# The last attention group of a first query tile, moved behind the head of the second tile

**Profile.** One profiled execution on the slowest core, in us unless ns is written; L12 is line 12 of the kernel. 1 busy time (PEld: TensorE's weight loads), 2 busy tenths in 40 slices (PEclk: granted clock), 3 DMA queues, 4 the chain that ended last, 5 costly groups with the idle time before them and its releaser, 6 DMA issues. The chain is left out here.

```text
span 2139.1 us, 41902 instructions
## 1 busy us (share of the span) xinstructions
PE 1988.4 (93%) x13752; PEld 933.6 (44%) x13752; DVE 1585.6 (74%) x2854; ACT 985.2 (46%) x1680; POOL 443.6 (21%) x434
## 2 busy tenths in 40 slices
PE   3888999999989999999989989999998999999995
PEld 1454344444455433444445533444445553344442
DVE  5887765688787676578877677558887777657888
ACT  3452434555534344455543344355553334345553
POOL 2432000022353200012244300002224320000223
PEclk9999999999989999999999999999998999999998
DMA  4130000011111000001101000001111000000111
GB/s 174 60 120 1 1 1 11 6 54 40 40 51 40 3 1 10 1 20 59 40 30 61 20 2 1 11 1 59 39 40 50 30 12 1 1 10 10 40 36 63
DMA packets 33423, 66.78 MB, mean 31 GB/s; under 512 B 3190, under 2 KB 3324, under 8 KB 32764
## 3 DMA queue, kind: packets, MB, share of 16 engines
q1 hardware_dynamic: 33276, 64.89, 9.1%
HBM read 48.10 MB, written 16.78 MB: 30 GB/s over the span
## 5 line engine op out<-in xcount | busy, mean ns | idle before, releaser
L353 PE MATMUL bank<-wpj,arena 128*128 (+1 forms) x2048 | 490.2, 382 | 9.4 <-DVE arena L1334 7.3
L691 ACT ACTIVATE arena<-bank 128x512 f32<-128x512 f32 (+1 forms) x560 | 321.4, 595 | 351.9 <-PE bank L353 329.7
L353 PE MATMUL bank<-xT,wfc 128*128 (+1 forms) x2048 | 481.8, 379 | 0.0
L353 PE MATMUL bank<-xT,wqkv 128*128 (+1 forms) x1536 | 362.6, 391 | 19.6 <-DVE xT L1085 6.5
L691 ACT ACTIVATE arena<-arena,wn 128x512 f16<-128x512 f32 x256 | 184.8, 722 | 288.1 <-PE bank L353 285.2
L353 PEld LDWEIGHTS bank<-wpj,arena 128*128 128x128 f16 x2048 | 197.1, 98 | 264.8 <-ACT xat L691 20.4
L1334 DVE SCALAR_TENSOR_TENSOR arena<-arena,wn 128x512 f16<-128x512 f32 x256 | 209.0, 817 | 139.6 <-ACT arena L691 133.9
L353 PEld LDWEIGHTS bank<-xT,wfc 128*128 (+1 forms) x2048 | 199.1, 98 | 241.2 <-issue 3.2
L353 PEld LDWEIGHTS bank<-xT,wqkv 128*128 128x128 f16 x1536 | 147.6, 100 | 220.3 <-issue 59.5
L1343 DVE TENSOR_TENSOR arena<-arena 128x512 f32<-128x512 f32 x240 | 212.1, 884 | 0.0
L926 POOL TENSOR_SCALAR arena<-arena 128x512 f16<-128x512 f32 x128 | 81.2, 634 | 507.4 <-ACT arena L691 479.3
(11 more groups left out here) (156 smaller groups left out, 2206.8 us busy)
## 6 DMA issues: line engine op xcount, KB each, us to landing
S<-in_L_attn_x SPq DMA_DIRECT2D x17, 1024.0 KB, 5.3
kvb<-in_L_attn_x SPq DMA_DIRECT2D x64, 256.0 KB, 2.7
out<-xat SPq DMA_DIRECT2D x64, 256.0 KB, 2.1
S<-in_L_attn_w_qkv SPq DMA_DIRECT2D x3, 1024.0 KB, 7.6
S<-in_L_ffn_W_fc SPq DMA_DIRECT2D x3, 1024.0 KB, 4.7
S<-in_L_ffn_W_proj SPq DMA_DIRECT2D x3, 1024.0 KB, 8.1
xat<-in_L_attn_w_out SPq DMA_DIRECT2D x1, 1024.0 KB, 11.9
xat<-in_L_ffn_W_fc SPq DMA_DIRECT2D x1, 1024.0 KB, 4.7
```

The source lines that it names most:

```text
L353: return nc.tensor.matmul(o, lhsT, rhs, start=start, stop=stop, skip_group_check=True, **kw)
L691: return nc.scalar.activation(o, i, f, **kw)
```

**Old kernel.**

| what | value |
|---|---|
| time, median of 3 (lowest to highest) | 2144.94 us (2141.38 to 2146.58) |
| the profiled execution: its time, its span | 2140.87 us, 2139.1 us |
| busy: TensorE, VectorE, ScalarE, GpSimd | 93%, 74%, 46%, 21% |
| TensorE's granted clock, mean of the span | 0.974 |
| the same from 226 to 251.9, 741 to 767, 1256 to 1282 and 1771 to 1797 us | 1.00, 1.00, 1.00, 0.87 |
| one VectorE pass that writes the low half of q (L1146, 128x512) | 691 ns |

**Task.**

```python
def _feature_map(x, rf):
    proj = jnp.einsum('bhnd,fd->bhnf', x, rf) / jnp.sqrt(jnp.float32(NUM_FEATURES))
    norm = jnp.linalg.norm(x, axis=-1, keepdims=True)
    return jnp.exp(proj - norm)
...
q_prime = _feature_map(q, random_features)
k_prime = _feature_map(k, random_features)
kv = jnp.einsum('bhnf,bhnd->bhfd', k_prime, v)
normalizer = jnp.einsum('bhnf,bhf->bhn', q_prime, k_prime.sum(axis=2))
out = jnp.einsum('bhnf,bhfd->bhnd', q_prime, kv)
out = out / (normalizer[..., None] + 1e-06)
out = jnp.transpose(out, (0, 2, 1, 3)).reshape(b, n, HIDDEN)
return jnp.einsum('bnh,oh->bno', out, w_out) + b_out
...
xn = _layernorm(x, axis=-1)
s = _L0_attn_ref(xn, L0_attn_w_qkv, L0_attn_w_out, L0_attn_b_out, L0_attn_random_features)
g = _silu(_L0_ffn_ref(xn, L0_ffn_W_fc, L0_ffn_ln_w, L0_ffn_ln_b, L0_ffn_W_proj))
x = x + s * g
```

**Modification.** The fourth `attend` of the first query tile comes after the features, the transposes of the norms, the first projection and the first subtraction of norms of the second tile. On VectorE the roots, the norm rows and the copy of the norms of the second tile come ahead of the second reciprocals, and the reciprocals, numerator and halves of the last groups come inside the second tile. On ScalarE the first two exponentials of the second tile come ahead of the remaining copies of the first.

```diff
--- before.py
+++ after.py
@@ -496,7 +496,7 @@
                                               ident32[r, r])
                 ins.then_inc(pe_kvt, 1)
 
-            def first_q_tile(b, noff):
+            def first_q_tile(b, noff, noff2):
                 f, q4 = snap(pe, b * FU + 32), snap(pe, 16 * b)
 
                 def fill(d):
@@ -526,9 +526,14 @@
                 minus_norms(3)
                 pe.wait_ge(v_ssb, 8 * b + 6)
                 attend(q4 + 2, f, 2)
-                attend(q4 + 3, f, 3)
+                q_features(snap(pe, b * FU + 40), qkT, 0)
                 pe.wait_ge(a_dn, q4 + 3 + 2)
                 norms_T(4 * b + 1, b)
+                project_T(snap(pe, b * PU + PI[2]), noff2, 0, (0,))
+                pe.wait_ge(v_nt, 4 * b + 1 + 2)
+                settle(pe, pe_own)
+                minus_norms(0)
+                attend(q4 + 3, f, 3)
 
             def q_tile(b, t, noff):
                 n, f = 4 * b + t, snap(pe, b * FU + 32 + 8 * t)
@@ -540,12 +545,14 @@
                     else:
                         out_project(b, TB - 2, d)
 
-                q_features(f, qkT, 0)
-                pe.wait_ge(v_nt, n + 1 + 1)
-                settle(pe, pe_own)
-                minus_norms(0)
+                if t > 1:
+                    q_features(f, qkT, 0)
+                    pe.wait_ge(v_nt, n + 1 + 1)
+                    settle(pe, pe_own)
+                    minus_norms(0)
                 for d in range(KD):
-                    fill(d)
+                    if d or t > 1:
+                        fill(d)
                     if d < KD - 1:
                         q_features(f, qkT, d + 1)
                         minus_norms(d + 1)
@@ -651,7 +658,7 @@
 
                 n0 = snap(pe, b * TB)
                 n3 = snap(pe, b * TB + TB - 1)
-                first_q_tile(b, snap(pe, ((n0 + 1) % SLOTS) * XS))
+                first_q_tile(b, snap(pe, ((n0 + 1) % SLOTS) * XS), snap(pe, ((n0 + 2) % SLOTS) * XS))
                 for t in range(1, TB):
                     q_tile(b, t, snap(pe, ((n0 + t + 1) % SLOTS) * XS) if t < TB - 1 else None)
                 pe.wait_ge(f_free, FU * b + FU + 2)
@@ -760,11 +767,7 @@
                 attention_high(q4, 0, 0)
                 denominators(q4 + 1, 1)
                 exps(3)
-                attention_high(q4 + 1, 0, 1)
                 denominators(q4 + 2, 2)
-                denominators(q4 + 3, 3)
-                attention_high(q4 + 2, 0, 2)
-                attention_high(q4 + 3, 0, 3)
 
             def q_tile(b, t):
                 f, q4 = snap(act, b * FU + 32 + 8 * t), snap(act, 16 * b + 4 * t)
@@ -775,12 +778,19 @@
 
                 exp_q(q4, f, 0)
                 exp_q(q4, f, 1)
+                if t == 1:
+                    attention_high(q4 - 3, 0, 1)
                 high(0)
+                if t == 1:
+                    denominators(q4 - 1, 3)
+                    attention_high(q4 - 2, 0, 2)
                 for d in range(1, KD):
                     exp_q(q4 + d, f, 2 * d)
                     exp_q(q4 + d, f, 2 * d + 1)
                     denominators(q4 + d - 1, d - 1)
                     high(d)
+                    if t == 1 and d == 1:
+                        attention_high(q4 - 1, 0, 3)
                     attention_high(q4 + d - 1, t, d - 1)
                 denominators(q4 + 3, 3)
                 if t < TB - 1:
@@ -1282,18 +1292,14 @@
                 square_low(h4, 3)
                 attention_low(q4, 0, 0)
                 sums_out(8 * b + 5, tbank)
+                roots(8 * b + 5)
+                norm_rows(4 * b + 1, 8 * b + 5)
+                norms_out(4 * b + 1)
                 reciprocals(q4 + 1, 1)
                 numerators(q4 + 1, 1)
-                roots(8 * b + 5)
-                norm_rows(4 * b + 1, 8 * b + 5)
+                reciprocals(q4 + 2, 2)
+                numerators(q4 + 2, 2)
                 attention_low(q4 + 1, 0, 1)
-                reciprocals(q4 + 2, 2)
-                norms_out(4 * b + 1)
-                numerators(q4 + 2, 2)
-                reciprocals(q4 + 3, 3)
-                attention_low(q4 + 2, 0, 2)
-                numerators(q4 + 3, 3)
-                attention_low(q4 + 3, 0, 3)
 
             def q_tile(b, t):
                 q4, h4, r = snap(dve, 16 * b + 4 * t), snap(dve, 32 * b + 20 + 4 * t), snap(dve, 8 * b + 5 + t)
@@ -1308,10 +1314,20 @@
                         square_low(h4, d)
 
                 fill(0)
+                if t == 1:
+                    dve.wait_ge(v_al, q4 - 2)
+                    reciprocals(q4 - 1, 3)
+                    numerators(q4 - 1, 3)
+                    attention_low(q4 - 2, 0, 2)
+                    dve.wait_ge(v_al, q4 - 1)
                 for d in range(KD - 1):
+                    if t == 1 and d == 1:
+                        dve.wait_ge(v_al, q4)
                     reciprocals(q4 + d, d)
                     numerators(q4 + d, d)
                     fill(d + 1)
+                    if t == 1 and d == 0:
+                        attention_low(q4 - 1, 0, 3)
                     attention_low(q4 + d, t, d)
                 reciprocals(q4 + 3, 3)
                 if last:
```

**Forecast.** TensorE, 93% busy, was taken to bound the kernel. Its waits of 5.2 us per row, less 0.6 us that stay, gave 4.6 us per row: 2144.9 - 18.5 = 2126.4 us, range 2121 to 2136.

**Outcome.** Faster: a run takes 1.2% less time than it did.

| what | before | after |
|---|---|---|
| time, median of 4 executions | 2144.82 us | 2118.28 us |
| lowest to highest | 2141.38 to 2146.58 us | 2117.57 to 2120.95 us |
| the profiled execution: time, span | 2140.87, 2139.1 us | 2120.95, 2119.1 us |
| TensorE's granted clock in it | 0.974 | 0.978 |

The ratio after to before is 0.988, 95% interval 0.9863 to 0.9898: 26.5 us less by the medians, 22 to 29 us by the interval. The forecast was 18.5 us less. The two profiled executions lie only 20 us apart: the one of before was faster than the four in the table, the one of after is the slowest of its four.

The account below looks back on a forecast made before the run.

Parts of the forecast that it names:

- The early norms: Before the norms' transposes: roots first on VectorE, norms about 2.4 us earlier, some 0.4 of TensorE's 1.64 us wait stays.
- The norms' copy under the projection: Before the norms' subtraction: the 2.76 us projection covers the copy of the norms, so TensorE's 1.5 us wait goes.
- Exponentials first: Before the next features: ScalarE's exponentials go first, the features find their banks freed, so TensorE's 2.1 us wait goes.
- The sum per row: First to second query tile: 5.2 us of TensorE waits less 0.6 us gives 4.6 us per row, 18.5 us in all.
- a wait of the moved attend: The last attend, now after the subtraction, may wait 0.2 us for the second numerator, done after the norms on VectorE.
- The way to the slower side: Moved VectorE and ScalarE passes delay the second tile: TensorE waits 6 us more per row, 2150 us; slower by over 0.3%: 0.05.
- a standstill was priced at its idle time alone: At the passage, TensorE's removed waits counted as 4.6 us per row, 18.5 us over four rows.

Follow-up runs that it names:

- the second comparison: The kernel after, unchanged, measured again beside the kernel before: 2120.18 us against 2143.03 us, ratio 0.9888 (0.9862 to 0.9913).

**Why the mechanism was forecast rightly and the gain too small.**

The main cause, shown by the traces: TensorE no longer stands three times at the passage from the first to the second query tile. The passage went from 36.3 to 31.4 us in the first three rows and from 36.9 to 31.5 us in the fourth, 145.8 to 125.6 us in all, so 20.2 us of the 26.5 us between the medians. Second traces of both kernels give 146.9 and 125.6 us.

- **The early norms.** The prediction put the norms 2.4 us earlier (238.8 instead of 241.22 us), TensorE's arrival at 238.4 and a remaining wait of 0.4 us. In the kernel after, the transposes started at 237.24 us, with a wait of 0.49 us; as it runs 1.61 us ahead at the sums of squares, that is 238.85 us on before's time axis. Right. With VectorE's old order put back alone, the wait was 2.9 us and the kernel took 2134.1 us.
- **The norms' copy under the projection.** The prediction dropped this 1.5 us wait. In the kernel after, the copy (0.42 us) lies wholly under the projection (2.83 us). Right.
- **Exponentials first.** The prediction dropped the 2.1 us wait for the features' banks. It is gone in the kernel after; with ScalarE's older copies put back ahead of the exponentials it returned as 2.4 us per row and the kernel took 2133.1 us. Right.
- **The sum per row.** The prediction took 5.2 us of waits, less 0.6 us that stay, as 4.6 us; measured were 4.96 us in the first three rows and 5.4 us in the fourth. It allowed 0.2 us in each row for a wait of the moved attend, which came in the fourth row alone. And a wait costs a little more than its idle time: in the first row TensorE's idle time fell by 4.81 us (36.32 - 31.02 against 31.36 - 30.87) and its busy time by another 0.15 us for the same matmuls. Matmuls that follow each other overlap: the features last 0.82 us, but the next matmuls begin 0.66 us after the features' start when nothing waits. In all, the passages gave 1.7 us more than the 18.5 us forecast.
- **The way to the slower side.** The moved VectorE and ScalarE work might have starved the second tile. It did not: in the first row TensorE's only wait in the whole passage is the 0.5 us, and VectorE and ScalarE have idle time again before the tile ends.
- **The step that failed: a standstill was priced at its idle time alone.** The term that was mis-sized is the 4.6 us per row, 18.5 us in all, which has nothing for the clock in the first three rows. For the fourth row the prediction saw that the clock fell and wrote that about the same is lost; that held, 5.4 us in the first pair of traces. The 18.5 us were read in an execution of 2140.9 us and taken from a median of 2144.9 us, as if the slower executions lost nothing more at these waits. With before's order kept and TensorE kept busy through its waits by redone matmuls, the passages stayed as long as they were (36.3 us) and the kernel was 3.2 us faster (ratio 0.9985, 0.9975 to 0.9995). That a standstill can lower the clock is shown for a longer wait: with VectorE's old order put back alone, the projection behind the 2.9 us wait ran at a mean granted clock of 0.59 to 0.66 in every row, mostly at the lower of the two levels (1.2 and 2.4 GHz), and took 4.13 to 4.45 us instead of 2.76; with that wait filled the clock was 1.00 in all rows and the time fell from 2134.1 to 2129.7 us. The Trainium skill, "TensorE: Matmul & The Clock Gate", Part 1: The HAM clock gate, says that the throttled state is the default and that activity releases it; these two traces agree (0.59 to 0.66 against 1.00).

So the passages gave 19.7 us at the full clock (before's fourth passage taken at 36.3 us), and the kernel with filled waits adds 3.2 us (1.1 to 5.4), argued to be clock: 22.9 us, 20.8 to 25.1. Over all executions measured here, 40 of before and 8 of after, the medians are 2144.0 and 2119.0 us, 25.0 us apart. The first comparison gave 26.5 us and the second 22.9 us. What is left, about 2 us, is inside the uncertainty.

Not shown: in which rows the unprofiled executions of before lost clock, and so whether the 3.2 us arise at the passages. Both of before's traces lose it in the fourth passage alone, where it cost 0.6 and 1.6 us, and the trace with filled waits is no shorter than they are outside the passages. A rival stays open, that executions of one kernel simply differ: the second comparison, with 22.9 us and a spread of 8 us for the kernel after, fits it too.

**What to carry to other kernels.**

Price a standstill of the engine that bounds the kernel at its idle time, plus the overlap lost at its ends, plus the granted clock behind it; the last is not in every trace, so compare the profiled execution's own time with the median before summing. A mean clock over the whole span says little about one stage: most of the time at the half clock lay elsewhere here. When an engine waits on a chain of small steps, look at what its in-order neighbours do just before that chain: here another order on TensorE, VectorE and ScalarE, with no arithmetic saved, was worth 1.2%. To test whether a wait costs more than itself, fill it with redone work that is overwritten and see if the time falls.

**What the runs showed of the hardware.**

- A 2.9 us standstill of TensorE was followed by a stretch at the half clock in all four rows of one execution; with 2.6 us of it filled the stretch was gone in all four. Standstills of 2.4 us, once per row, were followed by the full clock in the one execution traced, and two of 1.5 us in the fourth row of the kernel before by the half clock: in these runs the length of one standstill alone does not decide it.
- The same kernel loses a different amount of clock in different executions: 36.88 and 37.91 us for the same passage of the kernel before in two traces, and 8 us between the lowest and highest time, for the kernel before (19 executions) and after (4) alike.
- Clock lost in one stage can be made up in others: with the 2.9 us wait unfilled the passages were 6.2 us longer, and the whole traced execution only 4.8 us.
- More matmuls made the kernel faster, by little: 8 matmuls and four sets of features redone per row took 2144.3 to 2139.8 us (ratio 0.9985, 0.9975 to 0.9995).
